# First expert layer of a mixture-of-experts block with tokens stationary, and its units transposed on TensorE

## The diff under test

The first layer now has the tokens (`xT`, 128 features x 128 tokens) as the stationary side and 512 units of w1 as the moving side, so a bank of `QB` holds 128 tokens x 512 units. SiLU writes these rows into a new buffer `hid` (in A4, where the residual rows were staged before; so ScalarE waits once for their stores). TensorE transposes `hid` in groups of four 128 x 128 tiles, each group after the matmuls of the next bank, the last in the middle of the second layer. VectorE copies each group to `hidT`, and the second layer waits for these copies. The two PSUM banks `XB` of the token transposes are shared in turn by tokens and units.

```diff
+    hid = [A4[:, 0:2048], A4[:, 2048:4096]]
...
+    def xt_tok(i):
+        return 0 if i == 0 else 5 * (i - 1) + 4
+
+    def xt_hid(i, n):
+        return 5 * i + 1 + n if n < 3 else (5 * i + 5 if i + 1 < NB else 5 * i + 4)
...
         def tokens_transposed(i):
             pe.wait_ge(sm["dZg%d" % (i % 4)], 16 * (i // 4 + 1))
-            if i >= 2:
-                pe.wait_ge(sm["v_ev"], i - 1)
+            n = xt_tok(i)
+            if n >= 2:
+                pe.wait_ge(sm["v_ev"], n - 1)
             for c in range(KD):
-                ins = pe.matmul(out=XB[i % 2][:, c * 128:(c + 1) * 128], lhsT=zg[i % 4][:, c * 128:(c + 1) * 128],
+                ins = pe.matmul(out=XB[n % 2][:, c * 128:(c + 1) * 128], lhsT=zg[i % 4][:, c * 128:(c + 1) * 128],
                                 rhs=idn, is_transpose=True, start=(c == 0), stop=(c == KD - 1))
+            ins.then_inc(sm["t_xt"], 1)
+
+        def units_transposed(i, c4):
+            n = xt_hid(i, c4)
+            pe.wait_ge(sm["a_silu"], 4 * i + c4 + 1)
+            if n >= 2:
+                pe.wait_ge(sm["v_ev"], n - 1)
+            for c in range(4):
+                ins = pe.matmul(out=XB[n % 2][:, c * 128:(c + 1) * 128],
+                                lhsT=hid[i % 2][:, c4 * 512 + c * 128:c4 * 512 + (c + 1) * 128],
+                                rhs=idn, is_transpose=True, start=(c == 0), stop=(c == 3))
             ins.then_inc(sm["t_xt"], 1)
...
-            pe.wait_ge(sm["v_ev"], i + 1)
+            pe.wait_ge(sm["v_ev"], xt_tok(i) + 1)
             for n in range(4):
...
-                for m in range(4):
-                    for kc in range(KD):
-                        at = (n // 2) * 8192 + kc * 1024 + (4 * (n % 2) + m) * 128
-                        ins = pe.matmul(out=QB[n][:, m * 128:(m + 1) * 128], lhsT=W1R[s][:, at:at + 128],
-                                        rhs=xT[i % 2][:, kc * 128:(kc + 1) * 128],
-                                        start=(m == 0 and kc == 0), stop=(m == 3 and kc == KD - 1))
+                for kc in range(KD):
+                    at = (n // 2) * 8192 + kc * 1024 + (n % 2) * 512
+                    ins = pe.matmul(out=QB[n], lhsT=xT[i % 2][:, kc * 128:(kc + 1) * 128], rhs=W1R[s][:, at:at + 512],
+                                    start=(kc == 0), stop=(kc == KD - 1))
                 ins.then_inc(sm["t_hid"], 1)
+                if n > 0:
+                    units_transposed(i, n - 1)
...
             for kh in range(KH):
+                if kh == 8:
+                    units_transposed(i, 3)
                 if kh % 4 == 0:
-                    pe.wait_ge(sm["a_silu"], 4 * i + kh // 4 + 1)
+                    pe.wait_ge(sm["v_ev"], xt_hid(i, kh // 4) + 1)
...
+        def units_out(i, c4):
+            n = xt_hid(i, c4)
+            v.wait_ge(sm["t_xt"], n + 1)
+            v.tensor_copy(out=hidT[i % 2][:, c4 * 512:(c4 + 1) * 512], in_=XB[n % 2][:, 0:512]).then_inc(sm["v_ev"], 1)
 
         tokens_out(0)
         for i in range(NB):
+            for c4 in range(3):
+                units_out(i, c4)
             if i + 1 < NB:
                 tokens_out(i + 1)
+            units_out(i, 3)
             v.wait_ge(sm["t_ye"], 2 * (i + 1))
...
                 a.wait_ge(sm["t_hid"], 4 * i + n + 1)
-                if n == 0 and i >= 2:
-                    a.wait_ge(sm["t_ye"], 2 * (i - 1))
-                a.activation(out=hidT[i % 2][:, n * 512:(n + 1) * 512], in_=QB[n], func=AF.Silu).then_inc(sm["a_silu"], 1)
+                if n == 0 and i == 0:
+                    a.wait_ge(sm["dOut0"], 16 * 8)
+                    a.wait_ge(sm["dOut1"], 16 * 8)
+                a.activation(out=hid[i % 2][:, n * 512:(n + 1) * 512], in_=QB[n], func=AF.Silu).then_inc(sm["a_silu"], 1)
```

More of the change, by code:

```diff
@@ L1055, in tokens_out @@
         def tokens_out(i):
-            v.wait_ge(sm["t_xt"], i + 1)
-            v.tensor_copy(out=xT[i % 2], in_=XB[i % 2]).then_inc(sm["v_ev"], 1)
+            n = xt_tok(i)
+            v.wait_ge(sm["t_xt"], n + 1)
+            v.tensor_copy(out=xT[i % 2], in_=XB[n % 2]).then_inc(sm["v_ev"], 1)
+        def units_out(i, c4):
+            n = xt_hid(i, c4)
+            v.wait_ge(sm["t_xt"], n + 1)
+            v.tensor_copy(out=hidT[i % 2][:, c4 * 512:(c4 + 1) * 512], in_=XB[n % 2][:, 0:512]).then_inc(sm["v_ev"], 1)
         tokens_out(0)
         for i in range(NB):
+            for c4 in range(3):
+                units_out(i, c4)
             if i + 1 < NB:
                 tokens_out(i + 1)
+            units_out(i, 3)
             v.wait_ge(sm["t_ye"], 2 * (i + 1))
@@ L1381, in tokens @@
             if i >= 4:
-                g.wait_ge(sm["t_xt"], i - 3)
+                g.wait_ge(sm["t_xt"], xt_tok(i - 4) + 1)
             g.indirect_dma_start(out=zg[i % 4], out_offset=None, in_=zd,
```

## The program it belongs to

```python
def _moe(h, gate_w, w1, w2):
    t = h.reshape(B * S, D)                       # D = 1024
    logits = t @ gate_w
    top_v, top_i = jax.lax.top_k(logits, TOP_K)   # 2 of 8 experts
    gates = jax.nn.softmax(top_v, axis=-1)
    combine = jnp.zeros((T, N_EXP), t.dtype).at[jnp.arange(T)[:, None], top_i].add(gates)
    hid = jax.nn.silu(jnp.einsum('td,edh->teh', t, w1))   # h = 2048 units
    ye = jnp.einsum('teh,ehd->ted', hid, w2)
    out = jnp.einsum('te,ted->td', combine, ye)
    return out.reshape(B, S, D)
```

## The kernel as it stood

| | |
|---|---|
| time, median of 3 runs | 1616.82 us (1614.4 to 1803.33) |
| profiled execution | 1618.47 us, span of its slowest core (core 1) 1616.9 us |
| spans of the cores 0 to 7 | 1587.5, 1616.9, 1583.9, 1591.0, 1614.0, 1612.4, 1598.6, 1592.8 us |
| mean granted TensorE clock | 0.957 to 0.961 |
| busy on core 1 | PE 86%, PEld 49%, DVE 37%, ACT 34%, POOL 26% |

### One profiled run, no edit

How to read it: one execution, slowest core, us unless ns; L and a number is a source line. 1 busy time by engine, 2 the same in 40 slices (tenths; PEclk the granted TensorE clock), 3 DMA queues, 4 the chain that set the end, 5 groups by cost and what they waited for, 6 DMA issues and landing times.

```text
span 1616.9 us, 29608 instructions; the slowest of 8 cores (1583.9 to 1616.9 us)
## 1 busy us (share of the span) xinstructions
PE 1394.2 (86%) x11030; PEld 798.0 (49%) x11030; DVE 597.7 (37%) x1022; ACT 543.1 (34%) x710; POOL 427.8 (26%) x466
## 2 busy tenths in 40 slices
PE   1999968999996887996888664999999899989997
PEld 0555423444443343443343223767767576657665
DVE  2553556861245668546445364111111111111111
ACT  0334523221235556676668620111111111111111
POOL 2223000365101021020020031444444344434441
PEclk9999979999998999999999875999999999999999
DMA  9999998999999999979972355323836932973774
GB/s 192 229 108 110 113 121 100 205 168 110 170 111 108 111 142 163 113 127 155 109 142 89 115 170 177 62 57 63 249 57 203 312 61 41 321 194 60 246 200 103
DMA packets 85558, 229.78 MB, mean 142 GB/s; under 512 B 22000, under 2 KB 23024, under 8 KB 81072
## 3 DMA queue, kind: packets, MB, share of 16 engines
q0 software_dynamic: 72752, 172.59, 65.1%
q1 hardware_dynamic: 12672, 55.32, 10.9%
HBM read 520.39 MB, written 109.31 MB: 389 GB/s over the span
## 4 chain that ended last, share of the span: by engine, by line
PE 75%; DVE 10%; DMA 6%; issue 5%; ACT 3%; another core or an unknown queue 1%; DVEq 0%; POOL 0%; POOLq 0%; ACTq 0%
PE PO L603 16%; PE PSQ L587 16%; PE PSQ L454 7%; PE PO L471 5%; PE PSQ L321 3%; PE PSQ L409 3%; PE PSQ L312 3%; PE PO L489 3%; PE PSQ L388 3%; PE PSQ L361 2%; DMA N<-aWv 2%; DMA N<-wb,N 2%; PE PSQ L405 2%; PE PSQ L417 2%; PE PSQ L413 2%
## 5 line engine op out<-in xcount | busy, mean ns | idle before, releaser
L1155 ACT ACTIVATE N<-PSQ 128x1024 bf16<-128x1024 f32 (+1 forms) x320 | 277.1, 895 | 135.9 <-PE PSQ L454 66.4
L1195 ACT ACTIVATE N<-PSQ 128x512 bf16<-128x512 f32 x156 | 93.3, 598 | 504.3 <-PE PSQ L587 419.3
L454 PE MATMUL PSQ<-PTb,N 128*128 128x512 bf16 (+3 forms) x640 | 183.7, 358 | 53.6 <-ACT N L1155 31.0
L471 PE MATMUL PO<-N,accT 128*128 128x512 bf16 (+3 forms) x640 | 176.0, 358 | 3.7 <-DVE stg L930 3.6
L603 PE MATMUL PO<-accT,N 128*128 128x512 bf16 x640 | 147.9, 384 | 10.7 <-issue 5.6
L603 PE MATMUL PO<-N 128*128 128x512 bf16 x608 | 140.7, 382 | 10.8 <-issue 6.0
L587 PEld LDWEIGHTS PSQ<-WSb,accT 128*128 128x128 bf16 x2560 | 147.0, 99 | 5.7 <-issue 1.2
L587 PE MATMUL PSQ<-WSb,accT 128*128 128x128 bf16 x2560 | 148.6, 221 | 0.9 <-DVE WSb L1057 0.9
L1067 DVE TENSOR_SCALAR N<-PO,N 128x512 f32<-128x512 f32 x78 | 55.0, 747 | 241.2 <-PE PO L603 235.1
L587 PE MATMUL PSQ<-WSb,N 128*128 128x128 bf16 x2432 | 140.7, 220 | 2.6 <-DMA N<-wb,N 2.6
L587 PEld LDWEIGHTS PSQ<-WSb,N 128*128 128x128 bf16 x2432 | 139.0, 99 | 7.3 <-issue 2.8
(11 more groups left out here) (267 smaller groups left out, 1819.2 us busy)
## 6 DMA issues: line engine op xcount, KB each, us to landing
wb<-w POOLq DMA_DIRECT2D x16, 2048.0 KB, 64.5
wb<-w POOLq DMA_DIRECT2D x8, 4096.0 KB, 71.4
accT<-x SPq DMA_DIRECT2D x16, 512.0 KB, 24.1
yd<-accT SPq DMA_DIRECT2D x16, 512.0 KB, 11.6
A<-yd SPq DMA_DIRECT2D x16, 512.0 KB, 11.9
out<-A SPq DMA_DIRECT2D x16, 512.0 KB, 12.8
accT<-wb SPq DMA_DIRECT2D x1, 4096.0 KB, 15.5
N<-wb SPq DMA_DIRECT2D x1, 4096.0 KB, 16.4
```

The source lines that it names most:

```text
L454: ins = pe.matmul(out=bank[:, off:512], lhsT=N1v[:, p, kc * 128:(kc + 1) * 128], rhs=QP[p % 2][:, o * 512 + off:(o + 1) * 512], start=True ...
L471: ins = pe.matmul(out=PO[pi % 2][:, o * 512 + off:(o + 1) * 512], lhsT=accB[:, p * 3072 + kc * 192 + o * 64:p * 3072 + kc * 192 + o * 64 + ...
L1155: a.activation(out=PT[n % NP].rearrange("p (o n) -> p o n", o=2)[:, :, off:512], in_=PSQ[:, (n % 2) * 1024:(n % 2) * 1024 + 1024].rearrang ...
L1195: a.activation(out=hidT[i % 2][:, n * 512:(n + 1) * 512], in_=QB[n], func=AF.Silu).then_inc(sm["a_silu"], 1)
```

## Expected

TensorE was taken to bound the expert blocks: 0.89 us added less 0.24 us saved, net +0.65 us times 39 blocks, +25.5 us, less about 9 us of waits on core 4, near 1630 us; predicted 1632 us, range 1617 to 1645 us.

## On the chip

Run time went up by 1.2%.

| | before | after |
|---|---|---|
| time, median | 1615.61 us (4 runs) | 1633.65 us (4 runs, 1633.41 to 1638.19) |
| ratio | | 1.0115, 95% interval 1.0095 to 1.0136 |
| profiled execution | 1618.47 us | 1638.19 us |
| span of cores 4, 5 (profiled) | 1614.0, 1612.4 us | 1636.6, 1627.7 us |
| span of core 1 (profiled) | 1616.9 us | 1599.2 us |

The change makes the kernel slower by 1.15%, 18.0 us by these medians, against a forecast of 1632 us. One of the four runs of before, 1803.33 us, lies in a slower state of the chip; the ratios leave such runs out, the medians don't, and without it the median of before is 1614.4 us. In the profiled execution of after core 4 was the slowest; in its other three runs it was core 5, at 1631.9 to 1632.1 us, with core 4 at 1616.7 to 1628.4 us.

The account below looks back on a forecast made before the run.

Parts of the forecast that it names:

- The wider form gains 0.24 us per block: First layer, expert blocks: 32 matmuls of 512 columns take 6.91 us where 128 of 128 columns took 7.15 us.
- The transposes cost 0.89 us per block, all of it on the path: TensorE, expert blocks: 16 added transposes at 55.8 ns each, in TensorE's own order, so nothing hides their 0.89 us.
- The new handshakes (SiLU, transpose, copy, second layer) are free: Expert blocks: should cost nothing; SiLU has 1.7 us, copies use idle VectorE, last group is transposed 1.7 us before use.
- Waits for weights give back about 9 us on core 4, 3 us on core 1: TensorE's waits for weights requested two blocks ahead: 1.3 us more per two blocks shortens each; about 9 and 3 us off.
- The stops on core 1 may shrink, and it then ends between 1620 and 1639 us: Core 1 stops for "issue" in 27 blocks; 96 fewer first-layer matmuls and loads per block may shrink these; end 1620 to 1639 us.
- The strongest way to the other side: If instruction count causes the stops, they vanish everywhere and longer blocks hide nearly all weight waits: about 1610 us, slightly faster.

## Looking back

### Why the prediction was right

The measured time is 1633.65 us, inside the forecast of 1617 to 1645 us around 1632 us. The main cause of the loss is TensorE's own time for the 16 extra transposes of each of 39 blocks: 16 x 55.8 ns = 0.89 us, against 0.24 us that the wider matmuls give back. The undisturbed block, from the start of one first layer to the next, went from 14.50 to 15.15 us, and with the weights no longer fetched the expert part went from 567.0 to 592.6 us on cores without any wait or stop. The mechanism was right on the cores that set the time; that the result lies within 2 us of the forecast is in part luck, as core 1 shows below.

- *The wider form gains 0.24 us per block.* Right. Alone, without the transposes, it made the block 14.26 us and the kernel 0.6% faster (ratio 0.9941, 0.9915 to 0.9966). Four matmuls of 128 columns take 223 ns and one of 512 takes 216 ns; loading 32 weight tiles instead of 128 brought nothing beyond that, so these loads were hidden already. It makes 9.4 us of the whole kernel, worked out as 39 x 0.24.
  The Trainium skill, "TensorE: Matmul & The Clock Gate", "Step-by-step: what each phase is for", gives about 216 ns for 512 columns and 55.6 ns for 128; the trace agrees, with 216 and 55.8 ns. The same page of the Trainium skill, under "Back-to-back issue gap", gives 81 and 131 ns for a real stream of weight loads and matmuls. By those figures of the Trainium skill the first layer would have fallen, as an estimate, from 10.4 to 4.2 us; the trace doesn't agree: with a weight load for each matmul the old first layer took 7.15 us at 55.8 ns, and with 512 columns both layers run at 216 ns.
- *The transposes cost 0.89 us per block, all of it on the path.* Right. 16 more of them in the old kernel, with no new semaphore, made the block 15.39 us instead of 14.50 us. The price of a transpose is its distance to the next matmul, 55.8 ns, not the duration of 219 ns that its record shows. The Trainium skill, "TensorE: Matmul & The Clock Gate", "Part 4: PE-mode transpose", states about 275 ns in one kernel's context and puts most of it down to the latency of TensorE's access to SBUF; the record here has 219 ns, and in a train the transposes start 55.8 ns apart.
- *The new handshakes (SiLU, transpose, copy, second layer) are free.* Right: an undisturbed block of after has no idle time on TensorE, and 14.50 - 0.24 + 0.89 = 15.15 us leaves nothing for them. The only waits for a SiLU are one of 0.3 to 0.5 us on each of cores 0, 3, 4 and 7.
- *Waits for weights give back about 9 us on core 4, 3 us on core 1.* Right for the cores that set the time, and with this the loss is 18 us and not 25. On core 4 these waits fell from 32.9 to 24.6 us, and its expert part grew by 17.1 us where 16 were forecast; on core 5 they fell from 30.2 to 22.7 us, and the part grew by 15.9 us. On core 1 they fell by 9.6 us, from 12.3 to 2.7 us, so there the term was too small. That the gathers, requested two blocks ahead, have more time when a block is longer was the forecast's reason, and the sizes fit it; no run varied it alone.
  A wait costs more than its length, which the forecast left out. Behind a wait of 4.95 us on core 1 of the kernel before, the granted clock was 0.50 (the lower level, 1.2 GHz) from 1288.0 to 1292.5 us, and the 16 matmuls from 1287.95 us on took 5.85 us where 16 take 3.46 us.
- *The stops on core 1 may shrink, and it then ends between 1620 and 1639 us.* In most blocks of this core TensorE stopped once for "issue", for nothing that the profile shows, and lost 0.7 us. This step failed: the stops vanished altogether, and with them most of the waits for weights; the expert part fell from 608.1 to 595.7 us, it began 5.7 us earlier in a part that the change doesn't touch, and core 1 ended at 1599.2 us, 21 us below the lower bound. The stops were worth more than they looked: over the 35 blocks without a wait for weights, the distances of before add up to 22.6 us above 14.50 us, where the list of waits has 12.6 us for "issue" in the whole part. The forecast held because cores 4 and 5, at 1614.0 and 1612.4 us, stood 3 to 5 us behind core 1, and had no such stops; they set the time after. Had core 1 alone set the time, the result would have been far below the range. Among cores 0 to 3 alone the slowest went the other way, from 1616.9 to 1611.9 us. How far this can go was seen in the two kernels without fetched weights, 1603.35 us in the old form and 1605.6 us in the new one: there two cores of the old form ended some 20 us behind the others, one of them by stops in its trace, nearly as much as the transposes cost on all cores of the new one.

The strongest way to the other side, a time of about 1610 us, had these stops vanish everywhere and nearly all waits for weights hidden. The stops did vanish everywhere, but in the profiled execution of before they were repeated on cores 1 and 3 only, so the slowest core gained at most 3 us by it; and on core 4 24.6 us of waits for weights remained. On core 1 both came true, and it ended at 1599.2 us.

What stays open is what the stops are, physically. With GpSimd's gathers of weights and adds to `out` left out of 13 blocks they were gone from these blocks (on one core 15.2 us became 14.50 us and then 15.2 us again). With half of the short matmuls made wide they fell from 0.63 to 0.36 us per block, and with 16 more transposes they rose to 0.95 us. In the blocks with stops TensorE's signals to ScalarE come 1.8 us late as well, so what is held up is more than the next matmul. The fetching of instructions does not set them off as far as the trace shows: the queue that carries them moves 95 pieces of 16 KB in the kernel before, and on core 1 they begin anywhere from 0.2 to 13.1 us after the start of a block, while the stops end at 8.9 us of it. Which shared resource TensorE and GpSimd meet at was not tried, nor whether recording the trace has a part in it, nor why some cores have the stops in one execution and others in the next.

### What to carry to other kernels

Where a layer of 128-column matmuls already streams without gaps, making it four times as wide saves only the few ns between matmuls (here 0.24 us of 7.15 us), and four transposes of 55.8 ns on TensorE use that up; compare distances between starts, not durations. When a change lengthens each step of a kernel that prefetches by its own progress, take off what its waits for data may give back, core by core. Measure what a kind of stop costs by the distances between blocks, not by the idle time listed for it. And look at the second slowest cores: the change of the time is that of the maximum, and the core that leads before need not lead after.

### What the runs showed of the hardware

- TensorE stopped for 0.5 to 0.7 us per block on some cores, for "issue", just behind a train of 136 matmuls of 128 columns while GpSimd issued indirect DMAs; in single blocks 4 us and more. The stops moved between cores and executions (cores 1 and 3 of the kernel before, cores 1, 2 and 3 where GpSimd had one gather only in 13 blocks), grew with the number of short instructions (0.36, 0.63 and 0.95 us per block), and did not repeat with 512-column matmuls in both layers (15.15 us on all cores).
- They depend on when GpSimd issues. On cores 1 and 3 of the kernel before the block where GpSimd's row of four indirect DMAs began 3.6 us after the block's start instead of 2.6 us took 14.50 us, and so did the one where one of the four was missing.
- In most blocks with such a row the last SiLU of the first layer began 1.9 to 2.05 us after the first token transpose on cores 0 and 1, with or without a stop, and mostly 0.26 us after it where GpSimd had one gather only. Core 4 had 0.26 us with the row as well.
- Behind a wait of 4.95 us the granted clock of TensorE was 0.50 for 4.5 us, and matmuls of 512 columns started 427 ns apart instead of 216 ns.
- Gathers whose indices all lie beyond the bound still cost GpSimd about 1 us each, and blocks that have them can have these stops although no weights move.
